# Expert blocks that gather their tokens by row number instead of reading slot arrays

## What was changed

Tokens are stored once, in token order, into a plain array `Xt` (2048 rows) by one direct transfer per batch on SyncE. The row number in `Yt`, which `it` computes, holds the token in its lowest 11 bits: one more VectorE operation masks them into `tok_i`. Step `xl` moves from SyncE to GpSimd: it waits for `tok_i`, the four stores and the free buffer, and gathers the 128 tokens of each of four blocks with one indirect transfer per block. The slot arrays, their scatters, and their fill with zeros at the start (20 transfers of 256 KB) are gone. The two tile buffers `xg` stay, and so does the list of steps of each stream; MERGE, the order in which the streams are interleaved, is a new string of the same step counts throughout (not shown).

```diff
@@ -220,9 +220,9 @@
         slot_i = [sb(f"slot_i{i}", [P, 2, 16], I32) for i in range(2)]
         block_i = [sb(f"block_i{i}", [P, 40], I32) for i in range(2)]
         wblk = {0: Ring([wA[:, 512 * i:512 * i + 512] for i in range(6)] + [res[:, T * i:T * i + T] for i in range(4)]), 1: Ring([wA[:, 1152 * i:1152 * i + 1152] for i in range(3)])}
-        Xs, Yt = ([nc.dram_tensor(f"{n}{i}", (k * P, P), F32, kind="Internal").ap() for i in range(2)]
-                  for n, k in (("slots_x", 40), ("tokens_y", 72)))
-        row_i = [sb(f"row_i{i}", [P, 40], I32) for i in range(2)]
+        Xt, Yt = ([nc.dram_tensor(f"{n}{i}", (k * P, P), F32, kind="Internal").ap() for i in range(2)]
+                  for n, k in (("tokens_x", 16), ("tokens_y", 72)))
+        row_i, tok_i = ([sb(f"{n}{i}", [P, 40], I32) for i in range(2)] for n in ("row_i", "tok_i"))
         back = sb("back", [P, 4, 32])
         small = Ring([sb(f"sm{i}", [P, 64])[:, :] for i in range(6)])
         smq = Ring([sb(f"sq{i}", [P, 64])[:, :] for i in range(3)])
@@ -358,10 +358,10 @@
         dsp_mm, xt_tr, xl_tr, bu_mm, bd_mm, cb_tr = signals("experts_tensor", 6)
         idx_done, ids_done, xf_v, bh_v, cb_v = signals("experts_vector", 5)
         xt_sb, xf_a, bh_a, yb_a = signals("experts_scalar", 4)
-        xs_zero = signals("slots_zeroed", 1, 16)
+        tok_done = signals("tokens_ready", 1)
         back_done, iv_p, iv_q, it_done = signals("slots_split", 1), signals("places_marked", 1), signals("blocks_marked", 1), signals("rows_ready", 1)
         iv_mm = signals("rows_summed", 1)
-        xs_in = [signals(f"slots_filled{b}", 1, 16) for b in range(NB)]
+        xs_in = [signals(f"tokens_stored{b}", 1, 16) for b in range(NB)]
         wb_in = [signals(f"block_weights{i}", 1, 16) for i in range(10)]
         xg_in = [signals(f"block_tokens{i}", 1, 16) for i in range(2)]
         ys_out = [signals(f"block_stored{q}", 1, 16) for q in range(10)]
@@ -1409,6 +1409,8 @@
                 dv.wait_ge(*vstep.now())
                 dv.tensor_copy(row_i[lay][:, :], sum_).then_inc(*it_done.up(lay))
                 small.give(("it", lay), it_done.now())
+                dv.wait_ge(*it_done.at(lay))
+                dv.tensor_scalar(tok_i[lay][:, :], row_i[lay][:, :], NT - 1, None, ALU.bitwise_and).then_inc(*tok_done.up(lay))
 
             def cmb(lay, b):
                 y = [tH("yg", lay, b, k) for k in range(2)]
@@ -1992,17 +1994,16 @@
                 po.tensor_tensor(tU(b, n), tU(b, n), tF("u2", b, n), ALU.add).then_inc(*rot_u3.up(b, n))
                 tF.give(("u2", b, n), rot_u3.now())
 
-            def xt(lay, b):
-                tok = tH("tok", lay, b)
-                po.wait_ge(*idx_done.at(lay))
-                po.wait_ge(*xs_zero.at())
-                po.wait_ge(*xt_sb.at(lay, b))
-                for k in range(2):
-                    for t in range(4):
-                        i = slot_i[lay][:, k, 4 * b + t:4 * b + t + 1].bitcast(U32)
-                        po.indirect_dma_start(Xs[lay], IndirectOffsetOnAxis(i, 0), tok[:, t * P:(t + 1) * P], None) \
-                            .then_inc(*xs_in[b].up(lay))
-                tH.give(("tok", lay, b), xs_in[b].now())
+            def xl(lay, q):
+                po.wait_ge(*tok_done.at(lay))
+                for b in range(NB):
+                    po.wait_ge(*xs_in[b].at(lay))
+                for w in xg[lay].free(q):
+                    po.wait_ge(*w)
+                for g in range(4):
+                    i = tok_i[lay][:, 4 * q + g:4 * q + g + 1].bitcast(U32)
+                    po.indirect_dma_start(xg[lay](q)[:, g * P:g * P + P], None, Xt[lay], IndirectOffsetOnAxis(i, 0)) \
+                        .then_inc(*xg_in[q % 2].up(lay, q))
 
             def stored(lay, q):
                 po.wait_ge(*it_done.at(lay))
@@ -2013,7 +2014,7 @@
                         .then_inc(*ys_out[q].up(lay))
                 tH.give(("y", lay, q), ys_out[q].now())
 
-            return dict(nrm1=nrm1, qk2=qk2, mxT=mxT, xt=xt, ln2=ln2, bp=bp, bv=bv, ks0=ks0, clr=clr, rot=rot, st=stored)
+            return dict(nrm1=nrm1, qk2=qk2, mxT=mxT, xl=xl, ln2=ln2, bp=bp, bv=bv, ks0=ks0, clr=clr, rot=rot, st=stored)
 
         def sync(sy):
             def load(names, sig, view=None):
@@ -2035,23 +2036,17 @@
                 load(("mwin", "selq0"), tabs_in, True)
                 load(("wo0", "outp0"), wo_in, True)
                 load(("iota40", "iota128", "rows", "spare", "wqk1", "cos1", "sin1", "selq1", "selk1", "wvg1", "wo1", "lp1", "rt1", "la2", "rt2", "rb2"), l1_in)
-                sy.wait_ge(*zeroed.at())
-                for x in Xs:
-                    for q in range(10):
-                        sy.dma_start(x[T * q:T * q + T].rearrange("(g p) c -> p g c", p=P),
-                                     xg[0].aps[1].rearrange("p (g c) -> p g c", g=4)).then_inc(*xs_zero.up())
 
             def w2():
                 for n in ("wq2", "wk2", "wv2", "bv2", "wo2", "base2", "lb2"):
                     sy.dma_start(W[n], d[n]).then_inc(*l2_in.up())
 
-            def xl(lay, q):
-                for b in range(NB):
-                    sy.wait_ge(*xs_in[b].at(lay))
-                for w in xg[lay].free(q):
-                    sy.wait_ge(*w)
-                sy.dma_start(xg[lay](q).rearrange("p (g c) -> p g c", g=4), Xs[lay][T * q:T * q + T].rearrange("(g p) c -> p g c", p=P)) \
-                    .then_inc(*xg_in[q % 2].up(lay, q))
+            def xt(lay, b):
+                tok = tH("tok", lay, b)
+                sy.wait_ge(*xt_sb.at(lay, b))
+                sy.dma_start(Xt[lay][T * b:T * b + T].rearrange("(g p) c -> p g c", p=P), tok.rearrange("p (g c) -> p g c", g=4)) \
+                    .then_inc(*xs_in[b].up(lay))
+                tH.give(("tok", lay, b), xs_in[b].now())
 
             def wl(lay, k):
                 sy.wait_ge(*ids_done.at(lay))
@@ -2146,7 +2141,7 @@
                     sy.wait_ge(*out_done.now())
                     sy.nop()
 
-            return dict(init=init, xl=xl, wl=wl, cmb=cmb, w2=w2, clr=clr, stack=stack, mxT=mxT, wi3=wi3_, w3=w3, store=store)
+            return dict(init=init, xt=xt, wl=wl, cmb=cmb, w2=w2, clr=clr, stack=stack, mxT=mxT, wi3=wi3_, w3=w3, store=store)
 
         def streams():
             four = range(NB)
```

More of the change, by code:

```diff
@@ L27 @@
 MERGE = (
[L28 to L52, removed]
@@ L53 @@
-    "2ci2ci2ci2c")
+    "13alclcl2c2l2cl2clcl2c3l3clcl3cl2cl3cl4cl2cl2clc3lbcbj2c2jcj2c2bc2jcjbj2cjcbc2jcjcj2cjlcbcljbl2j2cjc"
+    "jcj3cbcjcjcbcjlbcjb5c2j2cjclcjcljcjcjcj2c2lbjljlbc3l4cj2cj3clc2lbj2cl2jc2lc3jbjljl2jlcjbcbcl2j2cbcjl"
+    "jcjcjcjcbjcj3cj4cbj2cjcjcb3c3jcb2jbjbjcb2ljcjcjcjcj5c2j2cj5cjc2j3c2bj3cb4cjcjcj2cbjl7cljc2l3jlcljb2l"
+    "cjcjcjclcj2cbc2l2cjclj2cjlclcjclj2lcljljblcbjclb2cj2cjcb2jbc2jl2jcjcljlbjbljljb5jbljcla2jljba2jl2jba"
+    "l2jlbjcjbl4jljb2lb3jljl2jbc3jla3jljcj2b2jbdjdjbd3j2bdjd2jabjd2jb2jbjdjb5ja2jb4jaj2b2jdcjb2jb2j3ebeje"
@@ new lines @@
+    "a2jejejce2j2eje3jej3ejeja2ej2ecedea3ea4ea2ec2ecd2ecd4ec4ecec2e2c5e6cb3cd2bececbdbe2bekbd2b2ekebe3bcb"
+    "dkebebebekb2ekbeb2e2bkdebe2bebebkb2e2bkebebebkdb2e2bkebecbekebecbebkbe2bebcebebkbcb3ebkbebcebkbekebc"
+    "d2bececbekbebcbec2bkbebdkbc2bekcbebebdekb2ckbcbcecbebebkbebebked2b2ebcek2bkbcbebe2c2bkdbecbebcbkbebk"
+    "bdbebebce2beced2kebebe2bkebebe2bkbce2b2ecke2bec2becebekbk2b2ede2bekbckbebebckek2bkcbeb2cke2bekekbebc"
+    "e2c2be2cebdbeke2bk2bebcecbecek2bckbkcbc2be2ce2bckbcb2ec2bc2bkbkbebekcebe2bcecebkb2ebcb2ecek2cbebe2ce"
@@ new lines @@
+    "bek2bcbcb2ebcebebkbebkbc2ecbkc2bcbcbkecebcbebkeb2ebcbekecb2ebkdecbcbekcbcbcbcebcebkebebk2b2ec2bc2bcb"
+    "kec2bk2e2bk2e2cbeckb2ecbebcebckb2ecbd2bckbebce2cbekbcbecbk2bd2ebkebeb2cbebe2bekbdbebebkbeckebek2bceb"
+    "eke2bcb2ec2bcbebec2kedbek2b2ebecbcbkecbececbk2ecec2kcb2ec2b2cebkbce2c2becebc2kbebkce2be2cekebe2cbebe"
+    "3cecbe2ce2becbk2beckcbebcb2eb2cebekcbebekebce2bek2becb2ebcecbekbebekcebcbcbecbedkecbe2cecebckebeb2ce"
+    "2bekeb2ceb2cbkebecbebebkece2bcekebecbcbecebeckckecb2e2c2becebecbkbebce2bcecbeke2bebebebkbebek2bek2b2"
@@ new lines @@
+    "e2bk2b4e2bke4bkbcbkebebkbebaebkebebk5bkc2bkbe2bebk2bkbc2ba2bk2bkbcbkbkbaebebkakbcdkbecbebdbek2bekbe2"
+    "bebebkbecebke2bk2ba2bcbk2bd2e2bk2bdbkebe2bdke2bkb2e2bkbeba2bke2b2e2bekebe2beceke2bk2bk2b2e3bebkeb2eb"
+    "ekebe2b2ebkbebekbebe2bekebd2b2ebk2bekbebebek2b2ebkbaebke2be2bebkbebebkebecbdbebke2bkbebeke2be2bebebk"
+    "2bekbabebkbkb2ebaebe2bkb2ebkbebdebdbkebebk3bk2ebkebe2k2edbe2bkbebaebekb2e2bebekb2ebkbebabebkebebdbeb"
+    "eke2b2eaekbebdbebekedbebkebek2b2ebebe2bebekbebdbebekbekb2e2bebke2bekebebe2bekbebebebebkekebebkbebekb"
@@ new lines @@
+    "ebebeb2ke2bde2bkbekbe2b2ebabebekbebekb2ebkb2ebde2bkebebe2bebekbebebek2b2ekbebkbebdebebebkb2e2bdb2ekb"
+    "ekb2ebebcbebebekbekebe2bebkebebebebk2ekebebkebebkebebekebebke2bek2ebe2b2ebek2b2ebekebeb2e2bekb2ebkbe"
+    "becbkbebebcbecbebeck2bekebeab2ebkbebekebecbebekbebebe2b2ekb2e2bkb2ebabekbekbebea2bekabebebebek2b2eab"
```

(3 more changed lines are left out.)

## The computation

```python
# layer 0 (expert width 256)                  # layer 1 (expert width 352)
topw, topi = top_k(softmax(h @ router.T), 2)  topw, topi = top_k(softmax(x @ router.T), 2)
g = gelu(h @ w1[e])                           g = silu(x @ gate[e].T) * (x @ up[e].T)
y += gates[t, e] * (g @ w2[e])                y += w[t, e] * (g @ down[e].T)
```

## The kernel as it stood

| | before |
|---|---|
| median of the timed runs | 1343.3 us |
| the profiled execution's own time | 1347.45 us |
| its span in the profile | 1345.7 us |
| mean granted TensorE clock | 0.94 |
| TensorE busy | 1206.4 us, 90% |
| VectorE busy | 917.4 us, 68% |
| ScalarE busy | 681.8 us, 51% |
| GpSimd busy | 354.2 us, 26% |
| bytes moved by DMA | 92.54 MB |
| packets and bytes of the software queue (indirect transfers) | 4544, 9.32 MB |

### One profiled run, no edit

One profiled execution on the slowest core, in us unless ns is written; L12 is line 12 of the kernel. 1 busy time (PEld: TensorE's weight loads), 2 busy tenths in 40 slices (PEclk: granted clock), 3 DMA queues, 4 the chain that ended last, 5 costly groups with the idle time before them and its releaser, 6 DMA issues.

```text
span 1345.7 us, 24182 instructions
## 1 busy us (share of the span) xinstructions
PE 1206.4 (90%) x9366; PEld 720.9 (54%) x9366; DVE 917.4 (68%) x1925; ACT 681.8 (51%) x1672; POOL 354.2 (26%) x363
## 2 busy tenths in 40 slices
PE   8966768878987786799999999999999999999999
PEld 4534446756654653566666666664544333333565
DVE  4688554535477778577676667767578787788376
ACT  3454224764765530055645454536566766666621
POOL 1232351232310304621412141241314351111000
PEclk9978868998999896599999999999999999999999
DMA  7200211342120300332432345323404044000000
GB/s 227 62 1 1 69 53 44 105 141 76 40 64 4 89 11 29 105 98 65 131 98 89 106 135 159 103 100 80 95 7 96 5 95 98 2 2 30 1 9 24
DMA packets 70494, 92.54 MB, mean 69 GB/s; under 512 B 10310, under 2 KB 54470, under 8 KB 68790
## 3 DMA queue, kind: packets, MB, share of 16 engines
q1 hardware_dynamic: 65836, 81.69, 21.7%
q0 software_dynamic: 4544, 9.32, 2.0%
HBM read 62.20 MB, written 28.77 MB: 68 GB/s over the span
## 4 chain that ended last, share of the span: by engine, by line
PE 72%; DVE 16%; ACT 5%; another core or an unknown queue 4%; issue 2%; DMA 1%; SPq 0%; ACTq 0%; DVEq 0%
PE psB L438 35%; PE psA L438 29%; PE psB L442 5%; DVE mx L1531 2%; ACT pbuf L1778 2%; PE psA L442 2%; DVE st L1197 1%; DVE pbuf L1210 1%; ACT pbuf L1864 1%; DVE pbuf L1218 1%; DVE arena L1118 1%; DVE arena L1142 1%; DVE st L1200 1%; DVE tF L1395 0%
## 5 line engine op out<-in xcount | busy, mean ns | idle before, releaser
L1864 ACT ACTIVATE pbuf<-psA 128x512 f32<-128x512 f32 (+3 forms) x768 | 351.2, 489 | 246.3 <-PE psA L438 233.9
L1531 DVE TENSOR_REDUCE mx<-psA 128x1 f32<-128x512 f32 (+3 forms) x520 | 326.4, 660 | 79.8 <-PE psA L438 73.0
L1778 ACT ACTIVATE pbuf<-psA,st,rq 128x128 f32<-128x128 f32 x256 | 113.9, 461 | 89.5 <-DVE st L1200 77.3
L438 PE MATMUL psA<-arena 64*64 64x128 f32 (+6 forms) x1504 | 154.1, 289 | 1.9 <-DVE mx L1531 0.7
L438 PE MATMUL psB<-pbuf,arena 128*64 128x128 f32 (+4 forms) x1536 | 130.7, 388 | 9.2 <-ACT pbuf L1790 7.6
L2012 POOL DMA_INDIRECT tokens_y<-tH,row_i x78 | 75.8, 972 | 238.8 <-ACT tH L1833 221.0
L438 PEld LDWEIGHTS psA<-arena 64*64 64x64 f32 (+3 forms) x1504 | 83.8, 136 | 58.2 <-ACT pbuf L1864 26.3
L438 PE MATMUL psA<-arena,w 96*128 96x512 bf16 (+4 forms) x320 | 110.9, 399 | 1.2 <-ACT pbuf L1790 0.4
L438 PE MATMUL psA<-w_mdiagT,w_identb 128*128 128x128 bf16 x512 | 108.8, 220 | 0.0
L438 PE MATMUL psA<-w,arena 102*128 102x512 bf16 (+5 forms) x272 | 83.7, 340 | 4.9 <-ACT pbuf L1864 4.3
L438 PE MATMUL psB<-xf,wA 128*128 128x128 f32 x564 | 81.6, 284 | 2.2 <-issue 1.1
(11 more groups left out here) (342 smaller groups left out, 2346.5 us busy)
## 6 DMA issues: line engine op xcount, KB each, us to landing
wA<-in_moe SPq DMA_DIRECT2D x39, 576.0 KB
wA<-in_moe SPq DMA_DIRECT2D x24, 256.0 KB
slots_x<-wA SPq DMA_DIRECT2D x20, 256.0 KB, 3.7
tH<-tokens_y SPq DMA_DIRECT2D x16, 256.0 KB, 4.0
res<-in_moe SPq DMA_DIRECT2D x15, 256.0 KB
wA<-slots_x SPq DMA_DIRECT2D x15, 256.0 KB
arena<-stack1k SPq DMA_DIRECT2D x4, 768.0 KB, 7.4
arena<-stack2k SPq DMA_DIRECT2D x8, 384.0 KB, 7.0
```

The source lines that it names most:

```text
L438: return pe.matmul(out, lhsT, rhs, start=start, stop=stop, skip_group_check=True)
L1531: dv.tensor_reduce(m[:, t, h:h + c], maxb(lay, b, n)("mx", lay, b, n)[:, 0:c * k].rearrange("p (c k) -> p c k", c=c), AX.X, ALU.max) \
L1778: a = ac.activation(sm[:, k, :], S[:, P * k:P * k + P], ACT.Exp, bias=st[:, 4 + k:5 + k], scale=rq(b)[:, 4 * h + k, kv, x:x + 1], accum_ou ...
L1864: ac.activation(pb(lay, b, s, j)[:, 0:T - q0_], scoreb("ex", lay, b, s, j)[:, 0:T - q0_], ACT.Exp, bias=0.0, scale=1.0) \
```

## On the chip

Change in run time: +4.5%.

The changed kernel takes 1403.42 us (median of ten runs, 1398.2 to 1413.99) against 1344.59 us of the kernel before on the same chip (ten runs): a ratio of 1.0446, 95% interval 1.0408 to 1.0485. It is about 59 us slower.

What follows compares the result with a forecast made beforehand. TensorE was taken to bound the kernel as a whole. Gains of 12 us idle, some 5 us clock and at most 1 us zero fill, less some 4 and 0 to 3 us for gathers, net about 14: 1329 us, range 1308 to 1350.

Steps and rivals of the forecast that it cites:

- What bounds the stretch of the scatters, and that it would be won: Layer 0's scatters, 140 to 215 us: removing 23 us of stalls wins TensorE 12 us of idle time, steadier clock some 5.
- That the bursts hold VectorE: Layer 0's scatters, 140 to 215 us: GpSimd's runs of scatters hold VectorE in three waits, together 23.1 us.
- 40 gathers for layer 0 in runs of four give some 4 us back: From 215 to 370 us, where TensorE idles 19.8 us: layer 0's gathers cost some 4 us as new short stalls.
- four issues of a microsecond delay nothing: Gathers on GpSimd, four per group of blocks: row numbers come earlier than 213.2 us, so issuing the gathers causes no delay.
- 0 to 3 us: Layer 1, TensorE busy 330 of 340 us at full clock: claimed cost of the second 40 gathers, with little to win.
- That the won time would last: Whole kernel: the time won at layer 0's scatters, less small costs of the gathers, leaves it about 14 us faster.
- The other side of the forecast: Layer 0: ten runs of four gathers each hold VectorE about 4 us, costing 40 against at most 22 won; slower, chance 0.13.

## Review

### Why the prediction was wrong

The prediction said 1329 us, 14 us faster; the kernel got 59 us slower (1344.6 to 1403.4 us). The main cause is that the 80 gathers are indirect transfers: while GpSimd issues such transfers one behind the other, TensorE's completions (its updates of the semaphores on which others wait) come late, and what waits for TensorE stands. With each gather replaced by a direct transfer of as many rows, on the same queue in the same place, the kernel took 1345.9 us: by the medians, the gathers' being indirect costs 57.6 us. Between the two profiles, whose spans differ by 64 us, some 20 us are busy time of TensorE for the same matmuls at a lower clock (1231.9 against 1212.4 us, clock 0.929 against 0.947), and the rest is idle time.

- **What bounds the stretch of the scatters, and that it would be won: right.** The prediction put 12 us of idle time and 5 us of clock, 17 us together, on taking the scatters out. The 900th matmul, at 202 us before, starts 18.9 us earlier after the change, and the clock of 140 to 215 us rose from 0.70 to 0.77. Further on the clock went the other way, which no term foresaw: 0.94 to 0.88 from 215 to 370 us and 1.00 to 0.93 from 570 to 910 us. Row numbers came earlier too (186.5 instead of 213.1 us).
- **That the bursts hold VectorE: the wrong engine.** The three unnamed waits of 7.8, 9.2 and 6.1 us under the scatters (three more, 3.3 us together, were left out) were read as VectorE held by GpSimd. VectorE waited for semaphores that only TensorE updates. In runs of indirect transfers 105 of 315 of TensorE's updates come over 0.5 us late, of VectorE's none of 162. This matters for the forecast: VectorE has slack (busy 68% of the kernel before), so a hold on it alone might be absorbed, while a late completion of TensorE, the engine that bounds the kernel, holds every engine that waits for it and in the end TensorE.
- **"40 gathers for layer 0 in runs of four give some 4 us back": the step that failed.** The term was about eight times too small: 33 us by the 2700th matmul, behind the last of these gathers, and 42 us by the 3900th, taken between the profiles with indirect and with direct transfers. The runs were not of four, and so it did not hold that "four issues of a microsecond delay nothing". A group's gathers wait on GpSimd behind the stores of the groups before it, and what had waited then goes out at once: three runs of 16 transfers (eight stores, eight gathers), 20 us each. One of them kept VectorE waiting for 19.4 us. With the gathers issued ahead, so that they wait for TensorE in between and the runs are of 8 at most, but for one pair 1.35 us apart, the same 158 transfers cost 30 us less (1372.9 us). And with the scatters of the kernel before put into the new order, where 32 of them go out in one run of 40 us, TensorE stood for 34.6 us at a stretch (1446.5 us).
- **"0 to 3 us" in layer 1: mis-sized as well.** Between the same two profiles, whose spans differ by 64 us, the other 22 us come behind the 3900th matmul. From 570 to 910 us TensorE's busy time fell from 330.3 to 315.0 us and the clock from 1.00 to 0.93: a stretch in which TensorE was at full clock and busy for 97% was not safe. Short runs alone had done no such harm there, for the kernel before also issues its stores in that stretch, in runs of four; the gathers doubled the transfers, and some runs are of eight now.
- **That the won time would last: wrong.** Even with direct transfers, and so without the cost of the gathers, the kernel is not faster (ratio 1.0021, 0.9986 to 1.0056). In the profile of that run the lead of 22 us at the 1200th matmul is down to 6.6 us at the 2700th. In the new order two groups of stores, eight indirect transfers, go out back to back in layer 0, where before they went by fours; this was seen in the trace and not tried by itself.
- **The other side of the forecast** was named: runs of four gathers that hold an engine for their whole length, 1361 us. Its direction was right and its size too small, since it too counted runs of four. It deserved more than its chance of 0.13: the trace of before already showed two stalls of 7.8 and 9.2 us under one run of 16 scatters, and the change put more transfers, 80 for 64, onto the same engine where TensorE was busier.

Other accounts were tried. The order of steps alone: the kernel with direct transfers has the new order too and takes 1345.9 us, so the order does not bring the loss. (With the old order the gathers take 1419.9 us, but there TensorE waits 60.4 us for gathered tokens, so this run prices another fault.) GpSimd's time: with direct transfers and 1.05 us of arithmetic ahead of each, which takes GpSimd longer than the gathers did, the kernel took 1350.1 us. Late tokens: in the changed kernel TensorE waited 2.5 us for gathered tiles. The amount of data: packets and bytes are the same with direct transfers.

What stays open is by what an indirect transfer holds TensorE up, and whether its matmuls run late or only their updates come late. Two groups whose modelled ends lie 4.1 us apart (282.42 and 286.56 us) have their updates 0.1 us apart (294.81 and 294.91 us), which speaks for finished work that is reported late; no run here settles it. Nor was it tried whether gathers with the row numbers in order would do the same: the direct transfers read rows that lie together, the gathers scattered ones. That stores and scatters, which write, came with the same late updates (72 of 264 in runs before the change) speaks for the indirection and not for the rows read.

### What to carry to other kernels

Before moving work onto a queue that works in order, write down what will stand ahead of it there: requests that waited behind one another leave in one run, and the long runs, more than the single transfers, were the cost here. Swapping the order back is no clean test where each order brings waits of its own; replacing one transfer by another in its place was. A transfer of 0.95 us on an engine that is idle three quarters of the time was not cheap, since it was paid for by the bound engine. When an engine's idle time ends "remote" or in an unnamed queue, look up which engine updates the semaphore it waits for before naming the culprit.

### What the runs showed of the hardware

- During runs of indirect transfers issued by GpSimd, TensorE's semaphore updates came late, in the changed kernel up to 12.4 us after the modelled end of the matmul. Late by over 0.5 us were 105 of 315 in such runs and 18 of 2053 elsewhere (13 at the program's end, 5 just behind a run); VectorE's and ScalarE's in the same runs 0 of 162 and 0 of 119. With a run of 32 scatters in 40 us TensorE stood for 34.6 us.
- A direct transfer of 128 rows of 512 bytes took GpSimd 562 ns on average, the indirect one 958 ns and 0.3 us of pause. In stretches of direct ones none of 110 updates of TensorE was late.
- The Trainium skill (SBUF — State Buffer, section SBUF: two separate sides) says that on the engines' side of that memory only the port pair shared by VectorE and GpSimd causes contention, and that TensorE never waits on anyone there. What is seen here fell on TensorE, and arithmetic on GpSimd in the same places did not bring it (1350.1 us), which speaks against the shared pair; the arithmetic was on small tiles (128x4), and larger ones were not tried.
